# An adaLN block with a long convolution and two experts: filter poles in one run, filler matmuls between convolution and mixer, another order of three loads

## The chip, the cores and the metric

The kernel runs on one core of a Trainium2 chip. The metric is device time in microseconds for one execution, as the median of three runs. A profile of one execution shows when each engine worked and what it waited for. Names of engines as the profile has them: PE is TensorE's matmuls, PEld its weight loads, DVE VectorE, ACT ScalarE, POOL GpSimd, SP SyncE (which only issues transfers here), and a q behind a name means that engine's sequencer.

## The reference

Input x is 32 sequences of 256 rows of 128 numbers, all float32. Cut to what matters:

```
mod = silu(c) @ wmod                       # six rows of 128 for each sequence: sa ca ga sb cb gb
h   = layernorm(x) * (1 + ca) + sa
z   = rmsnorm(h) @ in_proj.T               # 384 columns, then a causal convolution of 3 taps: x2, x1, v
f   = sum over 16 poles of residues * exp(log_poles * t)      # a filter of 256 taps per channel
y   = (causal_conv(x1 * v, f) + x1 * v * D_skip) * x2
y   = y @ out_proj.T + h
zm  = rmsnorm(y)
x   = x + ga * (y + (gelu(zm @ l1.T) * (zm @ l2.T)) @ l3.T)
h   = layernorm(x) * (1 + cb) + sb
x   = x + gb * (relu(h @ sw1 + sb1) @ sw2 + shared bias + the one expert of two that the gate picks for this row)
```

ga and gb are held away from zero (at least 0.25 in size, sign kept).

## The kernel before, in words

Five instruction streams are written out by hand, one for each engine, and semaphores order them. The 8192 rows are worked on in 16 groups of 512 rows (two sequences, NG = 16). There are four stages.

**Setup and phase 1** (0 to 138 us). A pipeline of 20 steps; step s brings group s through the layernorm (DVE, with POOL's roots), group s-1 to its squares (ACT) and root (POOL), group s-2 through transposes and the projection (PE), group s-3 through taps, group s-4 into `xv`. Steps 0 to 3 are written out and have setup work between them, the rest is a loop. Setup makes the filter: ACT writes 16 tiles `decay[n]`, POOL 16 diagonal matrices `pole_diag[n]` (`pole_columns`, L1018), PE sums their products in `pole_sum` (`sum_poles`, L1120), 12 ahead of the first transposes and 4 in step 2. DVE copies the sum (`filter_rows`, L734) after step 3 and makes the other modulation rows (`other_modulations`, L714 to L727) after step 1. SP stores the modulation rows when `mod_ready` is up, loads the last 8 groups of x (2 MB, L402), `w_sb` and `l3_sb`, waits for `filt_d`, stores the filter (L425), and waits until it is stored. Only then does it load the modulation rows of group 4 (`load_mod1`, L410) and the filter's Toeplitz tiles, one of 1 MB a step (L413). PE waits for `filt_d` as well at the end of step 3, as the loads overwrite what `sum_poles` reads. A float32 matmul appears in the trace as two pieces.

**Convolution** (138.5 to 161.3 us). PE multiplies the Toeplitz tiles with `xv` (L1193); ACT and DVE move 16 tiles out of PSUM, SP stores each (`store_y`). DVE then sets the constants of the sorting (L766 to L774, the last of which sets `sorting_set`) and the low part of two weights (L761, `w_lo_s`).

**Mixer** (166 to 406 us). Another pipeline: step s multiplies y and x2 of group s (DVE `yx`, L873), projects them (PE L1251), adds h (DVE L924), takes squares (ACT L644), the root (POOL), norms and transposes (ACT L637, PE L1128), splits the result in a high and a low part (ACT L640, DVE L850) and, a step later, runs three matmuls for each of six tiles (PE L1204) with GELU (ACT L619) and product (DVE L857), and the projection back (PE L1221). Steps later come the second layernorm, the gate's score and an indirect store of the rows sorted by expert (POOL L1077). SP's `step(s)` loads y and x2 of group s+1 when `yx` of group s-1 is made, then ga, x, gb and the scale and shift rows of older groups. The rows of group 0 are loaded ahead of `step(0)`.

**Experts** (407 to 636 us). 17 tiles of 512 sorted rows, PE without pause.

Ahead of the mixer's first step PE waits for `w_in` and `sorting_set`, and in step 2 for `w_lo_s`. The functions that the diff touches and what calls them:

Of the kernel before, what the change touches and what calls it, by code (L numbers as in the profile page):

```python
# [57 lines left out]
def adaln_block(nc, x, setup, wmod, win, weights, downs, raw, l3w, row_list, out, batch, length, poles, ff, hidden):  # L58
# [28 lines left out]
    with ExitStack() as ctx:  # L87
# [127 lines left out]
        names = """down_in setup_in time_in wmod_in win_in raw_in ups_in w_in x_first x_in0 x_in1 x_in2 rows_in mod_out filt_out silu mod_mm mod01_ready mod01_out mod_bcast mod_a mod_b mod_ready  # L215
        half_set diag_s decay_done filt_mm filt_zero filt_sum filt_d win_scaled w_hi_s w_lo_s
        bn1 mvar1 veps1 rstd1_s cent_s h_s sumsq1_s meps1 rms1_s hnorm_s trh hT_s z_s zx2_s acc_s x2_s tap1 conv_s
# [88 lines left out]
        pole_sum = bank[4][:, 0:length]  # L306
        POLES_FIRST = 12

# [75 lines left out]
        def _(sp):  # L384
# [73 lines left out]
            sp.dma_start(y_now[0][:, :], y_dram.ap()[:, 0:GT]).then_inc(yx2_in[0], 16)  # L458
            load_xin(0, 0)
            load_ga(0, 0)  # L460
            load_cs(0, 0)

            def step(s):
                if s == 2:
                    sp.dma_start(raw_sb[:, 2 * ff:], raw[:, 2 * ff:]).then_inc(S["ups_in"], 16)
                    sp.dma_start(down_raw[:, :], downs).then_inc(S["down_in"], 16)
                if s + 1 < NG:
                    wait(sp, "yx_s", s)
                    for t, d in ((y_now, y_dram), (x2_now, x2_dram)):
                        sp.dma_start(t[(s + 1) % 2][:, :], d.ap()[:, ds((s + 1) * GT, GT)]).then_inc(yx2_in[(s + 1) % 2], 16)  # L470
                if 2 <= s <= NG:
                    wait(sp, "gay_s", s - 2)
                    wait(sp, "l3g_s", s - 2)
                    load_ga(s - 1, (s - 1) % 2)
                    wait(sp, "l3_mm", (s - 2) * SEQ)
                    load_xin(s - 1, (s - 1) % 2)
# [214 lines left out]
        def _(dve):  # L691
# [17 lines left out]
            dve.tensor_scalar(row(0), m[:, P:2 * P], 1.0, None, ALU.add)  # L709
            dve.tensor_copy(row(1), m[:, 0:P]).then_inc(S["mod01_ready"], 1)  # L710

            def other_modulations():
# [118 lines left out]
            def setup_part(s):  # L831
                if s == 0:
                    scale_win()
                elif s == 1:
                    other_modulations()
                elif s == 3:
                    filter_rows()

# [163 lines left out]
        def _(pool):  # L1002
# [17 lines left out]
            hold(pool, "setup_in", 16)  # L1020
            pole_columns(0, POLES_FIRST)

# [25 lines left out]
            def setup_part(s):  # L1048
                if s == 0:
                    pole_columns(POLES_FIRST, poles)  # L1050

# [52 lines left out]
        def _(pe):  # L1104
# [11 lines left out]
            def sum_poles(first, end):  # L1116
                for n in range(first, end):
                    pe.wait_ge(S["decay_done"], n + 1)
                    pe.wait_ge(S["diag_s"], n + 1)
                    i = pe.matmul(pole_sum, pole_diag[n], decay[n], start=n == 0, stop=n == poles - 1, skip_group_check=True)  # L1120
                return i

            sum_poles(0, POLES_FIRST)
            pe.wait_ge(S["win_scaled"], 2)
# [43 lines left out]
            def setup_part(s):  # L1168
                if s == 2:
                    sum_poles(POLES_FIRST, poles).then_inc(S["filt_mm"], 1)  # L1170
                elif s == 3:
                    pe.wait_ge(S["filt_d"], 1)
# [23 lines left out]


            pe.wait_ge(S["w_in"], 32)
            pe.wait_ge(S["sorting_set"], 1)
# [7 lines left out]
            def step(s, q, loop=False):  # L1207
# [38 lines left out]
                if has(s, 0, loop):  # L1246
# [3 lines left out]
                    for j in range(TILES):  # L1250
                        i = pe.matmul(bank[2][:, j * P:(j + 1) * P], yx[:, j * P:(j + 1) * P], W("out"), start=True, stop=True)  # L1251
                    i.then_inc(S["outp"], 1)
                if has(s, 2, loop):
                    gate_and_value(2, LB)
# [134 lines left out]
```

## Time and profile before

| | before |
|---|---|
| median of 3 runs | 637.42 us (635.0 to 638.98) |
| the profiled execution | 637.86 us, of it 636.0 us from the first to the last instruction |
| mean granted TensorE clock | 0.939 of full speed |
| PE busy | 534.3 us, 84% |
| DVE busy | 438.6 us, 69% |
| ACT, POOL busy | 374.5 us, 59%; 296.6 us, 47% |
| DMA | 108.80 MB, mean 171 GB/s |

Busy shares are means over the four stages. Phase 1 (from 50 us) and the experts are PE's, the mixer is shared by all, and the places where the stages meet are waits. TensorE's clock has two levels; the profile gives it as a share of 2.4 GHz, so that 0.50 is 1.2 GHz.

### The profile page before, as it was taken

How to read it: one execution, taken by the hardware profiler on the slowest of the kernel's cores; microseconds unless marked ns; L12 is line 12 of the kernel's file. 1: busy time of each engine (PE TensorE's matmuls, PEld its weight loads, DVE VectorE, ACT ScalarE, POOL GpSimd, SP SyncE). 2: the span in 40 equal slices, each digit the busy share in tenths (PEclk: the TensorE clock that was granted, in tenths of full speed). 3: DMA queues.
4: the chain of work that ended last, by engine and by line, in shares of the span. 5: the costliest groups of instructions: out<-in, count | busy, mean ns of one | idle time of the engine just before them, and what ended most of it. 6: DMA issues, size and time to landing. Idle time of an engine off the chain costs nothing.

```text
span 636.0 us, 11061 instructions
## 1 busy us (share of the span) xinstructions
PE 534.3 (84%) x2948; PEld 394.3 (62%) x2948; DVE 438.6 (69%) x1044; ACT 374.5 (59%) x898; POOL 296.6 (47%) x332
## 2 busy tenths in 40 slices
PE   6989999989288888778877774099999999999990
PEld 3544544547277676666665654078888888888870
DVE  3878888512248787888889886357776776777671
ACT  6567787742145454544554433078787787787770
POOL 7445455410025777766677666302234324324324
PEclk9999999989779797999999997589999999999996
DMA  7678677528765545566556542435545545546531
GB/s 198 190 244 280 210 221 230 205 87 270 241 229 119 145 143 166 151 203 179 149 162 159 157 101 87 137 110 175 172 161 188 183 151 188 190 140 199 174 116 33
DMA packets 92177, 108.80 MB, mean 171 GB/s; under 512 B 6273, under 2 KB 75281, under 8 KB 92145
## 3 DMA queue, kind: packets, MB, share of 16 engines
q1 hardware_dynamic: 81200, 84.52, 45.2%
q0 software_dynamic: 6272, 17.08, 7.5%
q10 hardware_dynamic: 4672, 6.82, 3.1%
q8 instruction: 15, 0.25, 0.2%
q14 instruction: 18, 0.14, 0.1%
HBM read 64.74 MB, written 25.76 MB: 142 GB/s over the span
## 4 chain that ended last, share of the span: by engine, by line
PE 52%; DVE 15%; POOL 12%; issue 9%; ACT 5%; DMA 4%; SPq 0%; POOLq 0%; DVEq 0%; ACTq 0%
PE bank L1204 17%; PE bank L1306 14%; PE bank L1138 10%; PE bank L1128 5%; POOL roots L1069 4%; PE bank L1193 4%; ACT cent L630 3%; DVE marks L897 2%; POOL sorted_rows L1077 2%; PE bank L1163 2%; DVE cent L879 2%; DVE rows L881 2%; DVE zT_lo L850 1%; DVE product L883 1%; DVE stats L867 1%
## 5 line engine op out<-in xcount | busy, mean ns | idle before, releaser
L1095 POOL DMA_INDIRECT out<-o_rows,dst x68 | 72.7, 1069 | 153.1 <-DVE dst L976 136.9
L953 DVE TENSOR_TENSOR hid_lo<-hid,hid_hi 128x512 fp32r<-128x512 f32 x136 | 92.9, 691 | 58.4 <-ACT hid_hi L667 34.7
L1138 PE MATMUL bank<-hT,win_taps 128*128 128x512 f32 (+2 forms) x192 | 87.3, 591 | 0.0
L1077 POOL DMA_INDIRECT sorted_rows<-rows,pos x64 | 72.3, 1130 | 23.6 <-issue 23.0
L619 ACT ACTIVATE mlp<-bank 112x512 f32<-112x512 f32 x48 | 28.7, 599 | 84.9 <-PE bank L1204 84.9
L1138 PEld LDWEIGHTS bank<-hT,win_taps 128*128 128x128 f32 x192 | 35.2, 190 | 38.2 <-issue 35.3
L1204 PE MATMUL bank<-zT_hi,w_hi 128*112 128x512 f32 x96 | 42.3, 440 | 19.6 <-issue 14.6
L1204 PE MATMUL bank<-h2T_hi,pick_up 128*128 128x512 f32 x136 | 56.2, 413 | 0.0
L1306 PE MATMUL bank<-hid_hi,pick_down 128*128 128x512 f32 x136 | 53.5, 396 | 0.6 <-DVE hid_lo L953 0.6
L1221 PE MATMUL bank<-l3g,mlp 112*128 112x128 f32 x384 | 50.1, 281 | 0.5 <-DVE mlp L857 0.5
L1221 PEld LDWEIGHTS bank<-l3g,mlp 112*128 112x128 f32 x384 | 45.8, 193 | 3.0 <-DVE mlp L857 1.4
L666 ACT ACTIVATE hid<-bank,w_sb 128x512 f32<-128x512 f32 x51 | 35.2, 690 | 8.7 <-PE bank L1204 4.1
L857 DVE TENSOR_TENSOR mlp<-bank,mlp 112x512 f32<-112x512 f32 x48 | 32.9, 688 | 10.5 <-PE bank L1204 8.9
L661 ACT ACTIVATE hid_hi<-hid 128x512 fp32r<-128x512 f32 x34 | 21.5, 632 | 31.2 <-DVE hid L987 31.2
L1204 PE MATMUL bank<-zT_lo,w_hi 128*112 128x512 f32 x96 | 39.3, 410 | 0.0
L1204 PE MATMUL bank<-zT_hi,w_lo 128*112 128x512 f32 x96 | 39.3, 409 | 0.0
L817 DVE SCALAR_TENSOR_TENSOR acc<-bank,cst,acc 128x510 f32<-128x510 f32 (+1 forms) x32 | 23.9, 748 | 21.5 <-ACT acc L577 20.9
L1084 POOL TENSOR_TENSOR l3g<-l_sb,ga_rows 112x384 f32<-112x384 f32 x32 | 31.6, 1012 | 15.3 <-PE bank L1221 15.0
L1251 PE MATMUL bank<-w_sb,yx 128*128 128x128 f32 x128 | 22.4, 329 | 16.5 <-DVE yx L873 12.1
L666 ACT ACTIVATE hid<-bank,pick_up 128x512 f32<-128x512 f32 x51 | 34.6, 679 | 2.3 <-PE bank L1204 1.1
L630 ACT ACTIVATE cent<-rows,nmr,roots 128x128 f32<-128x128 f32 x64 | 26.3, 482 | 15.6 <-POOL nmr L1072 15.6
L667 ACT ACTIVATE hid_hi<-bank,w_sb 128x512 fp32r<-128x512 f32 x51 | 34.8, 682 | 0.0
(170 smaller groups left out, 1355.5 us busy)
## 6 DMA issues: line engine op xcount, KB each, us to landing
rows<-sorted_rows SPq DMA_DIRECT2D x17, 514.0 KB
pick_up<-w_both SPq DMA_DIRECT2D x17, 514.0 KB, 3.0
pick_down<-w_both SPq DMA_DIRECT2D x17, 514.0 KB, 3.1
toep_middle<-filter SPq DMA_DIRECT2D x8, 1024.0 KB, 7.3
toep_front<-filter SPq DMA_DIRECT2D x6, 1024.0 KB, 6.9
rows<-sorted_rows SPq DMA_DIRECT2D x17, 256.0 KB, 3.2
gate_rows<-stage ACTq DMA_DIRECT2D x16, 256.0 KB, 4.4
convolved<-stage SPq DMA_DIRECT2D x16, 256.0 KB, 4.2
```

The source lines that it names most:

```text
L630: i = act.activation(cent[:, j * P:(j + 1) * P], row_part(rows[(q - 3) % 4], ROW, X1, X1 + P)[:, j, :], ACT.Identity, scale=rstd2[:, j:j + ...
L666: act.activation(ring(hid, k), UB[k % 4][:, :], ACT.Relu, bias=bias)
L667: act.activation(ring(hid_hi, k), UB[k % 4][:, :], ACT.Relu, bias=bias).then_inc(S["hid_hi_s"], 1)
L857: dve.tensor_tensor(m, UB[(2 * n + 1) % 4][0:FW, :], m, ALU.mult).then_inc(S["mlp_s"], 1)
L953: dve.tensor_tensor(ring(hid_lo, k), ring(hid, k), ring(hid_hi, k).bitcast(F32), ALU.subtract).then_inc(S["hid_lo_s"], 1)
L1077: pool.indirect_dma_start(sorted_dram.ap(), bass.IndirectOffsetOnAxis(ap=pos[q % 2][:, j:j + 1], axis=0), rows[q][:, j * ROW:(j + 1) * ROW ...
L1095: pool.indirect_dma_start(out, bass.IndirectOffsetOnAxis(ap=dst[parity][:, j:j + 1], axis=0), o_rows[parity][:, j * P:(j + 1) * P], None). ...
L1128: i = pe.transpose(dst[:, j * P:(j + 1) * P], src[:, j * P:(j + 1) * P], ident)
L1138: i = pe.matmul(by_sequence(dst[:, :])[:, :, lag:], win_taps[:, at:at + P], by_sequence(h[:, :])[:, :, 0:length - lag], start=lag == 0, st ...
L1204: i = pe.matmul(dst, w, x[:, :], start=first, stop=last)
L1221: i = pe.matmul(L3B[b][:, j * P:(j + 1) * P], mlp[:, n * GT + j * P:n * GT + (j + 1) * P], l3g[:, (b * FFC + n) * P:(b * FFC + n + 1) * P] ...
L1306: i = pe.matmul(DB[parity][:, :], w, ring(x, k), start=k == 0 and n == 0, stop=k == CHUNKS - 1 and n == 2)
```

## The change

It does four things. The order of the pole work is changed: POOL makes 5 diagonals before the first root and 6 after it, DVE makes 5 (counted by a new semaphore `diag_dve`), PE sums all 16 in one run, and `filter_rows` goes to step 1, ahead of `other_modulations`. PE gets filler matmuls of 128x433 that nobody reads (`stay_busy`, into bank 3, which is free then): nine ahead of the mixer, one after the projection of step 0, two after that of step 1. SP loads y and x2 of group 1 ahead of x, ga and the scale and shift rows of group 0. The late weights (`raw_sb` from 2*ff on, `down_raw`, 768 KB each) are loaded at the head of step 7 in the place of step 2.

```diff
-        POLES_FIRST = 12
+        POOL_FIRST, POOL_END = 5, 11
...
             sp.dma_start(y_now[0][:, :], y_dram.ap()[:, 0:GT]).then_inc(yx2_in[0], 16)
-            load_xin(0, 0)
-            load_ga(0, 0)
-            load_cs(0, 0)
-
             def step(s):
-                if s == 2:
+                if s == 7:
                     sp.dma_start(raw_sb[:, 2 * ff:], raw[:, 2 * ff:]).then_inc(S["ups_in"], 16)
                     sp.dma_start(down_raw[:, :], downs).then_inc(S["down_in"], 16)
                 if s + 1 < NG:
                     wait(sp, "yx_s", s)
                     for t, d in ((y_now, y_dram), (x2_now, x2_dram)):
                         sp.dma_start(t[(s + 1) % 2][:, :], d.ap()[:, ds((s + 1) * GT, GT)]).then_inc(yx2_in[(s + 1) % 2], 16)
+                if s == 0:
+                    load_xin(0, 0)
+                    load_ga(0, 0)
+                    load_cs(0, 0)
...
             dve.tensor_copy(row(1), m[:, 0:P]).then_inc(S["mod01_ready"], 1)
+            for n in range(POOL_END, poles):
+                dve.tensor_scalar(pole_diag[n], ident, C("residues")[:, n:n + 1], None, ALU.mult).then_inc(S["diag_dve"], 1)
...
                 elif s == 1:
+                    filter_rows()
                     other_modulations()
-                elif s == 3:
-                    filter_rows()
...
-            pole_columns(0, POLES_FIRST)
+            pole_columns(0, POOL_FIRST)
...
                 if s == 0:
-                    pole_columns(POLES_FIRST, poles)
+                    pole_columns(POOL_FIRST, POOL_END)
...
-            sum_poles(0, POLES_FIRST)
+            sum_poles(0, poles).then_inc(S["filt_mm"], 1)
...
             def setup_part(s):
-                if s == 2:
-                    sum_poles(POLES_FIRST, poles).then_inc(S["filt_mm"], 1)
-                elif s == 3:
+                if s == 3:
                     pe.wait_ge(S["filt_d"], 1)
...
+            pe.wait_ge(S["w_in"], 32)
+            pe.wait_ge(S["sorting_set"], 1)
+
+            def stay_busy(count):
+                spare_bank = bank[3]
+                width = min(cst.shape[1], spare_bank.shape[1])
+                for _ in range(count):
+                    pe.matmul(spare_bank[:, 0:width], ident, cst[:, 0:width], start=True, stop=True)
+
+            stay_busy(9)
+            pe.wait_ge(S["w_lo_s"], 1)
...
                     i.then_inc(S["outp"], 1)
+                    if isinstance(s, int) and s < 2:
+                        stay_busy(s + 1)
```

PE at the start, before. The first row is the broadcast of the first modulation rows, `toep_middle` stands for the poles, `hnorm` for the transposes of group 0 and then 1:

```order
L1112 MATMUL bank<-xv,cst 128x256 x4
L1120 MATMUL bank<-toep_middle 128x256 x12
L1128 MATMUL bank<-cst,hnorm 128x128 x4
L1163 MATMUL bank<-hT,win_x 128x512
L1138 MATMUL bank<-hT,win_taps 128x512
L1138 MATMUL bank<-hT,win_taps 128x2x255
L1138 MATMUL bank<-hT,win_taps 128x2x254
L1120 MATMUL bank<-toep_middle 128x256 x4
L1128 MATMUL bank<-cst,hnorm 128x128 x4
```

The same place of the changed kernel:

```order
L1113 MATMUL bank<-xv,cst 128x256 x4
L1124 MATMUL bank<-toep_middle 128x256 x16
L1132 MATMUL bank<-cst,hnorm 128x128 x4
L1167 MATMUL bank<-hT,win_x 128x512
L1142 MATMUL bank<-hT,win_taps 128x512
L1142 MATMUL bank<-hT,win_taps 128x2x255
L1142 MATMUL bank<-hT,win_taps 128x2x254
L1132 MATMUL bank<-cst,hnorm 128x128 x4
```

Four pole products moved from behind the projection of group 0 to ahead of its transposes; the number of products is the same.

PE where the convolution ends and the mixer begins, before (`toep_late` is the last convolution tile, `yx` the projection of groups 0 and 1, `znorm` the transposes of group 0):

```order
L1193 MATMUL bank<-toep_late,xv 32x256 x4
L1193 MATMUL bank<-toep_late,xv 32x128 x4
L1251 MATMUL bank<-w_sb,yx 128x128 x8
L1128 MATMUL bank<-cst,znorm 128x128 x4
L1204 MATMUL bank<-zT_hi,w_hi 112x512
```

The same place of the changed kernel:

```order
L1195 MATMUL bank<-toep_late,xv 32x256 x4
L1195 MATMUL bank<-toep_late,xv 32x128 x4
L1207 MATMUL bank<-cst 128x433 x9
L1264 MATMUL bank<-w_sb,yx 128x128 x4
L1207 MATMUL bank<-cst 128x433
L1264 MATMUL bank<-w_sb,yx 128x128 x4
L1207 MATMUL bank<-cst 128x433 x2
L1132 MATMUL bank<-cst,znorm 128x128 x4
L1217 MATMUL bank<-zT_hi,w_hi 112x512
```

Twelve filler matmuls (L1207) are new, in three places.

SP's transfers at the mixer's start, before:

```order
L458 DMA y_now<-convolved 128x512
L434 DMA xin<-x 128x4x128
L437 DMA ga_rows<-modulation 128x2x128
L440 DMA cs_rows<-modulation 128x2x256
L470 DMA y_now<-convolved 128x512
L470 DMA x_now<-gate_rows 128x512
L470 DMA y_now<-convolved 128x512
L470 DMA x_now<-gate_rows 128x512
L465 DMA raw_t<-raw 128x1536
L466 DMA down_raw<-downs 128x1536
```

The same place of the changed kernel:

```order
L458 DMA y_now<-convolved 128x512
L466 DMA y_now<-convolved 128x512
L466 DMA x_now<-gate_rows 128x512
L434 DMA xin<-x 128x4x128
L437 DMA ga_rows<-modulation 128x2x128
L440 DMA cs_rows<-modulation 128x2x256
L466 DMA y_now<-convolved 128x512
L466 DMA x_now<-gate_rows 128x512
```

The pair of group 1 went ahead of three loads of group 0, and the two late weights left this place (they stand ahead of the pair of group 8 now).

## Rows read from the trace of the kernel before

**Rows 1.** The page: the chain that ended last, share of the span.

```profile
PE 52%; DVE 15%; POOL 12%; issue 9%; ACT 5%; DMA 4%; SPq 0%; POOLq 0%; DVEq 0%; ACTq 0%
```

**Rows 2.** Timeline of PE, 0 to 60 us: start, us, what [idle before <-releaser].

```profile
11.79 7.61 PE L1120 MATMUL bank<-toep_middle 128*128 128x256 f32 x24
...
24.05 1.89 PE L1120 MATMUL bank<-toep_middle 128*128 128x256 f32 x8
...
34.87 0.65 PE L1128 MATMUL bank<-cst,hnorm 128*128 128x128 f32 x4 [2.50 <-DVE toep_front L736]
...
41.79 0.60 PE L1128 MATMUL bank<-cst,hnorm 128*128 128x128 f32 x4
...
49.20 0.65 PE L1128 MATMUL bank<-cst,hnorm 128*128 128x128 f32 x4 [0.38 <-ACT hnorm L562]
```

**Rows 3.** Timeline of DVE, 18 to 41 us.

```profile
20.43 0.27 DVE L714 TENSOR_SCALAR xv<-bank 32x128 f32<-32x128 f32 x1
...
22.44 0.48 DVE L727 SCALAR_TENSOR_TENSOR xv<-xv 32x128 f32<-32x128 f32 x2
...
33.92 0.41 DVE L734 COPY toep_front<-bank 128x256 f32<-128x256 f32 x1
...
40.41 0.80 DVE L779 SCALAR_TENSOR_TENSOR res<-res,mv,mod 128x128 f32 x1 [0.86 <-DMA mod<-modulation]
```

**Rows 4.** Timeline of SP, 0 to 60 us (transfers as they are issued).

```profile
23.49 0.73 SPq L402 DMA_DIRECT2D res<-x  x1
24.27 4.94 SPq L422 DMA_DIRECT2D w_sb<-weights  x1
...
34.55 0.34 SPq L425 DMA_DIRECT2D filter<-toep_front  x1
36.44 0.38 SPq L410 DMA_DIRECT2D mod<-modulation  x1
```

**Rows 5.** Transfers issued from 20 to 40 us: KB (of one piece), us to landing.

```profile
res<-x SPq DMA_DIRECT2D x1, 0.5 KB, 10.0
```

**Rows 6.** Timeline of DVE, 160 to 176 us.

```profile
162.56 0.16 DVE L774 TENSOR_SCALAR b_relu<-w_sb 128x8 f32<-128x8 f32 x1
...
169.04 0.69 DVE L873 TENSOR_TENSOR yx<-y_now,x_now 128x512 f32<-128x512 f32 x1 [3.50 <-DMA y_now<-convolved]
...
174.57 0.69 DVE L873 TENSOR_TENSOR yx<-y_now,x_now 128x512 f32<-128x512 f32 x1 [1.92 <-DMA x_now<-gate_rows]
```

**Rows 7.** Timeline of PE, 166 to 185 us, and below one row from 204 us.

```profile
169.88 2.05 PE L1251 MATMUL bank<-w_sb,yx 128*128 128x128 f32 x8 [8.67 <-DVE yx L873]
...
177.18 1.06 PE L1128 MATMUL bank<-cst,znorm 128*128 128x128 f32 x4
...
204.48 1.14 PE L1251 MATMUL bank<-w_sb,yx 128*128 128x128 f32 x8
```

**Rows 8.** The chain that ended last in order of time: start, us, what.

```profile
66.80 0.86 PE bank L1163 x2
...
138.52 22.73 PE bank L1193 x512
...
179.75 2.87 PE bank L1204 x6
```

**Rows 9.** Stretches: length, PE busy, granted clock, DMA share, GB/s.

```profile
136.00:137.00 1.00, 0.00 (x0) 1.00 0.00 0
139.00:140.00 1.00, 1.00 (x20) 0.54 0.37 75
166.00:166.50 0.50, 0.00 (x0) 0.89 0.00 0
```

**Rows 10.** Timelines of SP and DVE in step 7, and the landing of a late weight.

```profile
240.59 0.47 SPq L470 DMA_DIRECT2D y_now<-convolved  x1
...
251.69 0.68 DVE L873 TENSOR_TENSOR yx<-y_now,x_now 128x512 f32<-128x512 f32 x1
...
raw_t<-raw SPq DMA_DIRECT2D x1, 768.0 KB, 7.2
```

More of the change, by code:

```diff
@@ L215, in adaln_block @@
         names = """down_in setup_in time_in wmod_in win_in raw_in ups_in w_in x_first x_in0 x_in1 x_in2 rows_in mod_out filt_out silu mod_mm mod01_ready mod01_out mod_bcast mod_a mod_b mod_ready
-        half_set diag_s decay_done filt_mm filt_zero filt_sum filt_d win_scaled w_hi_s w_lo_s
+        half_set diag_s diag_dve decay_done filt_mm filt_zero filt_sum filt_d win_scaled w_hi_s w_lo_s
         bn1 mvar1 veps1 rstd1_s cent_s h_s sumsq1_s meps1 rms1_s hnorm_s trh hT_s z_s zx2_s acc_s x2_s tap1 conv_s
@@ L1118, in sum_poles @@
                     pe.wait_ge(S["decay_done"], n + 1)
-                    pe.wait_ge(S["diag_s"], n + 1)
+                    if n < POOL_END:
+                        pe.wait_ge(S["diag_s"], n + 1)
+                    else:
+                        pe.wait_ge(S["diag_dve"], n + 1 - POOL_END)
                     i = pe.matmul(pole_sum, pole_diag[n], decay[n], start=n == 0, stop=n == poles - 1, skip_group_check=True)
                 return i
-            sum_poles(0, POLES_FIRST)
+            sum_poles(0, poles).then_inc(S["filt_mm"], 1)
             pe.wait_ge(S["win_scaled"], 2)
```

## The prediction, made blind

> **What bounds the kernel now.** The page's chain shares come first: PE has 52% of the chain that ended last, DVE 15%, POOL 12% [rows 1]. So a change that is not about the long PE stages pays only at a junction, where PE waits. The change touches two junctions, and PE's own timeline shows both. In the filling of phase 1, PE waits 2.50 us at 34.87 for the filter on DVE and 0.38 us at 49.20 for `hnorm` [rows 2]; from there to 138 us it is busy without a gap, so everything there moves by what PE's step at 49.20 moves, and by nothing else. Between convolution and mixer PE waits 8.67 us for the first `yx` at 169.88 [rows 7], and comes back slow. The rest of the mixer runs in rounds of about 13.3 us through POOL, ACT and DVE, and the experts run on PE; neither is edited apart from two transfers.
>
> **Part 1, the filter.** PE's pole products: the first 24 pieces (12 products) take 7.61 us from 11.79 to 19.40, the last 8 take 1.89 us at 24.05 [rows 2]. In one run all 16 end at about 19.4 + 1.8 = 21.2. DVE's five diagonals fit in its idle time ahead of the first layernorm rows, since POOL's root came later there than DVE; that root now comes some 1.8 us earlier, but PE is in the poles until 21.2 whatever POOL does, so this gains nothing by itself. PE's total up to the second transposes is the same.
>
> What is gained is the wait of 2.50 us on `filt_d`. What is late next? SP's queue. Between the store of the modulation rows and the store of the filter stand the load of the last x rows, issued at 23.49, and `w_sb`, whose issue alone took 4.94 us as the queue was full [rows 4]; the x rows landed 10.0 us after issue [rows 5], at 33.5. The filter's store was issued at 34.55 and done at 36.44, and then the rows of group 4 were loaded [rows 4], for which DVE waited until 40.41 [rows 3]. That DVE wait, by way of group 5's root, made `hnorm` late at 49.20. In the changed kernel DVE waits for PE's poles until 21.2, copies the filter (0.63 us, from 33.92 to SP's 34.55 [rows 3, 4]) and only then makes the other modulation rows, which took 2.5 us from 20.43 to 22.92 [rows 3]. They end at 21.2 + 0.6 + 2.5 = 24.3, which is 1.3 us later than before, and the x load behind them is 1.3 us later too: landed at about 34.9. The filter's store is issued at about 31.2, behind those 2 MB. If it drains in its turn, it is done 1.2 to 1.4 us behind x, at 36.1 to 36.3, where it was done at 36.44. **Gain 0.1 to 0.3 us**, plus a few tenths since DVE's rows of group 4 no longer run beside POOL's product: I take 0.4.
>
> Two bounds around that. If the store did not queue behind x, it would be done at 33.1, and the next limit is PE itself. Its step 4 then starts at about 34.2, not at 34.87, as the poles delay the first squares on ACT and with them `hnorm` of group 1 by about 1.1 us; steps without a wait are 41.79 - 34.87 = 6.92 us [rows 2], so step 6 starts at 34.2 + 13.8 = 48.0 to 48.1, and the gain is 1.1. On the other side, if x lands later than I think, the loss is half a microsecond. Range -0.5 to +1.1.
>
> The Trainium skill, DMA: Bandwidth & Descriptors, section Queues, rings and completion order, says that each DMA engine takes the descriptors of one ring in ring order. By that the store stays behind x and the term is near 0.2; without it 1.1. The landing times above agree with ring order.
>
> **Part 2, the filler ahead of the mixer.** A projection of 512 float32 columns takes 0.86 us [rows 8], so one of 433 takes 0.86 x 433 / 512 = 0.72 us at the high clock. Nine take 6.5 us. They may start when DVE has set its last constant, at 162.56 + 0.16 = 162.7 [rows 6], 1.5 us behind the convolution's end (138.52 + 22.73 = 161.25 [rows 8]); they end at 169.2. The first projection waited for `yx`, at 169.04 + 0.69, until 169.88 [rows 6, 7]: the filler is hidden, with 0.6 us to spare. Were the clock low from 162.7, it would end at 175.7. But the granted clock fell only at about 166 (0.89 over the half microsecond from 166.0), 4.8 us behind the last matmul [rows 9]. So the filler starts fast, and PE is fast at 169.88. The projection takes 1.14 us in place of 2.05 [rows 7], and `y2` of group 0 is 0.9 us earlier.
>
> **Part 3, group 1's rows earlier.** `yx` of group 1 waited for `x_now` until 174.57 [rows 6], behind x, ga and shift rows (640 KB) in SP's queue. With 512 KB in front of it in place of 1152 KB, at the 200 to 300 GB/s of that stretch, it lands near 171.5, before DVE is free of `y2` at 171.7. So `yx` of group 1 is made at 171.75, its projection runs from 172.5 to 173.6, and the two fillers behind it (1.4 us) end at 175.0, ahead of anything that PE has to do. Before, that projection ended at 177.4 and held up the transposes of group 0, which stand behind it at 177.18 [rows 7]; their input had been ready 4.3 us after `y2` of group 0. Now `y2` is done at 171.7, the input at 176.0, the transposes are done at 176.6, both ACT and DVE splits at 178.1, and the first tile starts at 178.25 in place of 179.75 [rows 8]. **Gain 1.5 us.**
>
> **Part 4, the clock behind that.** Between 175.0 and 178.25 PE has only 0.6 us of work. Ahead of the convolution a like pattern, idle from 135.7 to 138.5 but for 0.63 us, let the clock fall at 139.5 [rows 9]. So I expect it to fall again at about 179, and to be back 3.5 to 4 us later, as before: PE's six pieces at 179.75 took 2.87 us [rows 8] and would take 1.6 if fast (2.87 x 1.14 / 2.05). With the clock low I take 0.2 us of gain for the stretch before the fall; with the clock high it is 1.6 us, projection included. In this stretch PE sets the pace until 189, so both reach the end.
>
> **Part 5, the late weights in step 7.** No wait of the mixer's first rounds but the one of `x_now` names a DMA, so taking the two loads from step 2 frees nothing else. In step 7 they stand ahead of `y_now` of group 8, issued at 240.59 and needed at 251.69 [rows 10]. That transfer lands some 5.3 us after issue; the issue of the two weights adds 1.2 us, and their 1.5 MB 4 to 5 us. It lands at 251 to 252. I take zero, with up to 3 us of loss.
>
> **Sum.** 0.4 + 1.5 + 0.2 = 2.1 us off the profiled execution's 637.86, which is 0.44 us above the median of 637.42: the forecast is 637.42 - 2.1 = **635.3 us**.
>
> **The rivals.** *A, the forecast:* the clock falls again at 179. 40%. *B, the clock stays high through the entry:* the filler of steps 0 and 1 is enough. For it speaks that pauses of 1.5 us in the mixer left the clock alone, against it the fall at 139.5. It gives 637.42 - 0.4 - 1.5 - 1.6 = 633.9. 30%. *C, the clock falls inside the filler,* as 1.5 us are idle at its head: five of its 18 pieces of 0.36 us take double, it ends near 171, the first projection is 1.1 us late but fast, the entry gains 0.3 and the sum is 636.7. 12%. *D, the late weights hit step 7,* and this is slower than before: `yx` of group 8 waits 3 us, as the weight that took 7.2 us to land [rows 10] competes with the indirect stores of that round; it decides against the change once `yx` is more than 2.1 us late, and gives 635.3 + 3 = 638.3. 12%. *E, more than 1%:* a clock that stays high in the mixer's later rounds too, and a gain of 1.1 in phase 1. Rounds with a low clock were only some 0.5 us longer than others, so more than 6.4 us is hard to reach. 6%.
>
> The Trainium skill, TensorE: Matmul & The Clock Gate, Part 1, says that the throttled state is the default and activity releases it, and that the point of change differs between runs of one kernel. By that rule A, B and C are in part a matter of phase, so the same kernel may show 633.9 in one run and 636.7 in another. The trace of one execution can't show it.
>
> **How the numbers follow.** Faster by over 1% means under 631.0, slower means over 643.8; within 1% is about what a measurement of this kernel can't tell from no change, as its three runs spread over 4 us. E gives faster 6%; A, B, C and most of D lie within 1%, 91%; a late weight that stalls several rounds is the remaining 3%. The range leaves out E and the far end of D: from 633.9 less the 0.7 that phase 1 may add and about 1 us of scatter, 632.2, to D's 638.3.
>
> **What would show it.** PE's wait on `filt_d` is gone, and DVE's wait for `mod` of group 4 ends near 40.2; if it ends before 39.5, ring order did not hold. `mod_ready` is later by 1.3 us. The filler runs from 162.7 to 169.2 with a granted clock of 1.00; the first projection takes 1.1 us; `yx` of group 1 starts near 171.8 without a DMA wait; the first tile starts 1.5 us earlier relative to the convolution's end; the clock falls near 179 (A) or not (B). In step 7 `yx` of group 8 names no DMA. I am wrong in kind if PE's filler runs at the low clock and delays the projection, or if a wait on SP's moved loads appears.

## The result, and the profile after

| | before | after |
|---|---|---|
| median (20 runs each) | 637.11 us (635.0 to 639.11) | 633.8 us (629.16 to 638.05) |
| ratio to before | | 0.995, 95% interval 0.9932 to 0.9968 |
| the profiled execution | 637.86 us, span 636.0 | 634.07 us, span 632.2 |
| mean granted TensorE clock | 0.939 | 0.967 |
| PE busy | 534.3 us | 534.0 us |

The forecast was 635.3 us with a range of 632.2 to 638.3. The change takes 3.3 us off, half a per cent: within 1%, inside the range, and close to rival B (633.9) rather than to the forecast itself. Ratios and intervals are worked out over all runs of both kernels, so they are not exactly the quotient of two medians. PE is busy as long as before although it computes 24 filler pieces more, as fewer pieces run at the low clock.

Both spans can be cut at the same four places. The start of the convolution moved by 0.1 us the wrong way (138.52 to 138.62). From there to the first tile of the mixer it is 39.59 us where it was 41.23: 1.64 us gained. From the first tile to the next load of scale and shift rows (`cs_rows` in the timeline of SP: 199.91 before, 196.66 after) it is 18.45 us where it was 20.16: 1.71 us gained. The rest of the mixer (207.40 for 207.56 us) and the experts (228.14 for 228.53) give 0.55. These five add to the 3.8 us between the spans.

**Phase 1.** PE's timeline after; columns are start, us, what, and in brackets the idle time before with its releaser. They answer to [rows 2].

```profile
11.73 9.56 PE L1124 MATMUL bank<-toep_middle 128*128 128x256 f32 x32
21.13 0.60 PE L1132 MATMUL bank<-cst,hnorm 128*128 128x128 f32 x4
...
34.13 0.65 PE L1132 MATMUL bank<-cst,hnorm 128*128 128x128 f32 x4 [0.71 <-ACT hnorm L562]
...
41.49 0.66 PE L1132 MATMUL bank<-cst,hnorm 128*128 128x128 f32 x4 [0.28 <-ACT hnorm L562]
...
49.32 0.66 PE L1132 MATMUL bank<-cst,hnorm 128*128 128x128 f32 x4 [0.75 <-ACT hnorm L562]
```

The wait of 2.50 us on the filter is gone. Three smaller waits on `hnorm`, 1.74 us together, stand in its place, and the step that had begun at 49.20 begins at 49.32. The queue of SP and the rows of group 4 on DVE show why; they answer to [rows 3, 4].

```profile
24.94 0.73 SPq L402 DMA_DIRECT2D res<-x  x1
25.71 5.11 SPq L422 DMA_DIRECT2D w_sb<-weights  x1
...
31.36 0.43 SPq L425 DMA_DIRECT2D filter<-toep_front  x1
36.35 0.38 SPq L410 DMA_DIRECT2D mod<-modulation  x1
```

```profile
21.33 0.42 DVE L736 COPY toep_front<-bank 128x256 f32<-128x256 f32 x1 [2.95 <-PE bank L1124]
...
40.27 1.85 DVE L781 SCALAR_TENSOR_TENSOR res<-res,mv,mod 128x128 f32 x4 [1.13 <-DMA mod<-modulation]
```

```profile
filter<-toep_front SPq DMA_DIRECT2D x1, 192.0 KB, 5.0
```

The filter is copied 12.6 us earlier than in [rows 3], but its store is issued only 3.2 us earlier, since SP stands for 5.11 us in the issue behind x. It then lands 5.0 us after its issue (third fence, the list of transfers issued from 30 to 33 us), where it had been done 1.9 us after it. So the rows of group 4 are loaded at 36.35 instead of 36.44.

**Between convolution and mixer.** PE after, answering to [rows 7, 8].

```profile
162.97 6.78 PE L1207 MATMUL bank<-cst 128*128 128x433 f32 x18 [1.67 <-DVE b_relu L776]
169.87 1.13 PE L1264 MATMUL bank<-w_sb,yx 128*128 128x128 f32 x8
170.84 0.89 PE L1207 MATMUL bank<-cst 128*128 128x433 f32 x2
172.38 1.16 PE L1264 MATMUL bank<-w_sb,yx 128*128 128x128 f32 x8 [0.65 <-DVE yx L874]
173.37 1.62 PE L1207 MATMUL bank<-cst 128*128 128x433 f32 x4
176.05 0.66 PE L1132 MATMUL bank<-cst,znorm 128*128 128x128 f32 x4 [1.06 <-ACT znorm L637]
178.21 0.46 PE L1217 MATMUL bank<-zT_hi,w_hi 128*112 128x512 f32 x1 [1.50 <-DVE zT_lo L851]
```

The idle 8.67 us ahead of the first projection are filled but for 1.67, the projections take 1.13 and 1.16 us instead of 2.05, and no pause up to the first tile is longer than 1.50. On DVE the second and third `yx` answer to [rows 6]: the second names no DMA any more, the third now waits for one.

```profile
171.65 0.68 DVE L874 TENSOR_TENSOR yx<-y_now,x_now 128x512 f32<-128x512 f32 x1
...
175.90 1.17 DVE L874 TENSOR_TENSOR yx<-y_now,x_now 128x512 f32<-128x512 f32 x1 [1.63 <-DMA x_now<-gate_rows]
```

That new wait is ahead of a projection (at 179.67) that PE reaches only behind the six pieces of the first tile, so nobody waits for it. The granted clock, the third figure behind PE's busy time, decides what follows. First after, then before, which stood at 0.50 there:

```profile
179.00:180.00 1.00, 1.00 (x7) 1.00 0.21 52
180.00:181.00 1.00, 1.00 (x9) 1.00 0.56 176
```

```profile
180.00:181.00 1.00, 1.00 (x3) 0.50 1.13 348
```

PE's pieces per microsecond say the same as the clock column: nine in the microsecond from 180 after, three before.

**Step 7.** The late weights, the first of them shown below, stand ahead of `y_now` and `x_now` of group 8 on SP (timeline of SP, list of transfers, timeline of DVE; they answer to [rows 10]).

```profile
236.98 0.47 SPq L461 DMA_DIRECT2D raw_t<-raw  x1
```

```profile
x_now<-gate_rows SPq DMA_DIRECT2D x1, 256.0 KB, 10.2
```

```profile
248.70 0.69 DVE L874 TENSOR_TENSOR yx<-y_now,x_now 128x512 f32<-128x512 f32 x1 [2.50 <-DMA x_now<-gate_rows]
```

`yx` waits 2.50 us for the transfer, as rival D had it, but the two rounds around it, from one load of `cs_rows` to the next, take 14.16 and 11.78 us, 25.94 together, no more than two rounds of about 13.3. The wait costs nothing that this trace shows; late_at_2 below tests it.

### The profile page after: what moved, and what is told of

The parts are those of the page before. It is cut to its first block, busy times and chain, and to the rows that moved or that the text cites. A ratio compares the mean times of both kernels' runs of the same rounds, so it can differ in the third digit from the quotient of the medians.

```text
span 632.2 us, 11111 instructions
## 1 busy us (share of the span) xinstructions
PE 534.0 (84%) x2972; PEld 390.2 (62%) x2972; DVE 440.2 (70%) x1049; ACT 374.5 (59%) x898; POOL 292.6 (46%) x327
## 4 chain that ended last, share of the span: by engine, by line
PE 55%; DVE 13%; POOL 12%; issue 10%; ACT 4%; DMA 3%; SPq 1%; POOLq 0%; DVEq 0%; ACTq 0%
PE bank L1217 16%; PE bank L1321 14%; PE bank L1142 10%; POOL roots L1070 5%; PE bank L1132 5%; PE bank L1195 4%; ACT cent L630 3%; DVE marks L898 2%; DVE rows L882 2%; DVE cent L880 2%; POOL sorted_rows L1078 2%; PE bank L1167 2%; DVE zT_lo L851 2%; PE bank L1124 2%; DVE product L884 1%
## 5 line engine op out<-in xcount | busy, mean ns | idle before, releaser
L1217 PE MATMUL bank<-zT_hi,w_hi 128*112 128x512 f32 x96 | 40.3, 420 | 21.2 <-issue 14.9
L661 ACT ACTIVATE hid_hi<-hid 128x512 fp32r<-128x512 f32 x34 | 21.5, 632 | 31.2 <-DVE hid L988 31.2
L1217 PE MATMUL bank<-zT_lo,w_hi 128*112 128x512 f32 x96 | 37.9, 395 | 0.0
L1217 PE MATMUL bank<-zT_hi,w_lo 128*112 128x512 f32 x96 | 37.9, 395 | 0.0
L1085 POOL TENSOR_TENSOR l3g<-l_sb,ga_rows 112x384 f32<-112x384 f32 x32 | 31.7, 1015 | 13.3 <-PE bank L1234 13.0
L667 ACT ACTIVATE hid_hi<-bank,pick_up 128x512 fp32r<-128x512 f32 x51 | 34.7, 681 | 0.0
```

What stands on the lines that cost most here:

```text
L667: act.activation(ring(hid_hi, k), UB[k % 4][:, :], ACT.Relu, bias=bias).then_inc(S["hid_hi_s"], 1)
L1085: i = pool.tensor_tensor(l3g[:, b * FFC * P:(b + 1) * FFC * P].rearrange("p (n c) -> p n c", c=P), l3_sb[:, :].rearrange("p (n c) -> p n c ...
L1217: i = pe.matmul(dst, w, x[:, :], start=first, stop=last)
```

## The experiments

All ratios are to the kernel before, timed on the same chip beside it (637.0 to 637.3 us in the three sets of runs), with the 95% interval. Kernels of different sets are compared by their ratios and not by their medians. The marks come from one profiled execution of each, and one execution can differ from its kernel's median by several microseconds: the convolution's start; from there to the first tile; from there to the next load of `cs_rows`.

| kernel | median us (runs) | ratio | conv. start | to first tile | to next cs_rows |
|---|---|---|---|---|---|
| before | 637.2 (23) | | 138.52 | 41.23 | 20.16 |
| after | 633.8 (20) | 0.995 | 138.62 | 39.59 | 18.45 |
| poles_only | 637.15 (12) | 0.9982 [0.996, 1.0004] | 138.19 | 41.96 | 19.79 |
| entry_only | 634.97 (12) | 0.9951 [0.9927, 0.9975] | 138.44 | 39.35 | 18.45 |
| no_filler | 637.33 (12) | 0.9991 [0.997, 1.0012] | 138.61 | 41.17 | 20.19 |
| old_order | 638.42 (12) | 1.0006 [0.9984, 1.0028] | 138.99 | 44.07 | 18.44 |
| nine_only | 635.92 (12) | 0.9976 [0.9951, 1.0002] | 134.93 | 40.07 | 20.11 |
| late_at_2 | 633.85 (6) | 0.9943 [0.9922, 0.9964] | 138.19 | 39.41 | 18.44 |
| store_first | 633.27 (6) | 0.9912 [0.9881, 0.9944] | 137.66 | 39.50 | 19.50 |
| warm_start | 630.28 (6) | 0.9891 [0.9868, 0.9913] | 134.75 | 39.21 | 18.45 |
| warm_store | 630.76 (6) | 0.9904 [0.9869, 0.9938] | 135.47 | 39.25 | 18.43 |
| entry_warm | 636.17 (12) | 0.9979 [0.996, 0.9997] | 140.85 | 40.54 | 18.46 |
| before_warm | 639.28 (12) | 1.0029 [1.0014, 1.0044] | 140.37 | 41.33 | 20.05 |

### The two halves: the filter part alone, and all but the filter part

poles_only is the kernel before with the first of the four edits. It was expected so:

> The kernel before with the filter part alone (5 and 6 diagonals on GpSimd, 5 on VectorE, one run of 16 products, filter rows in step 1). Theory: the filter is ready at 22 us but its store still lands behind the 2 MB of x, near 36.3 us, so TensorE's step at 49.2 us stays where it was, the convolution begins at 138.5 us within 0.3, and the time is that of the kernel before, 637 us. Rival: the part gives the 1 us that a removed 2.5 us wait seems to promise and something in the changed kernel's entry took it back; then the convolution begins at 137.5 us and the time is 636 us.

entry_only is the changed kernel with that edit taken back (cut to TensorE's part of it):

```diff
-            sum_poles(0, poles).then_inc(S["filt_mm"], 1)
+            sum_poles(0, POLES_FIRST)
...
-                if s == 3:
+                if s == 2:
+                    sum_poles(POLES_FIRST, poles).then_inc(S["filt_mm"], 1)
+                elif s == 3:
                     pe.wait_ge(S["filt_d"], 1)
```

> The changed kernel with the filter part undone (12 and 4 diagonals on GpSimd, products in two runs, filter rows in step 3). Theory: the filter part gives nothing at the usual start, so the time is within 0.7 us of 633.8, a little above it because the rare runs with an early clock (below) gain less. Rival: the filter part has a share of 1 us and more; then 635.

poles_only's interval takes in 1, and entry_only's ratio of 0.9951 is that of the whole change, 0.995. So the gain is made between convolution and mixer, and the filter part alone is worth nothing that can be told from noise. The median of entry_only, 634.97, lies where the rival had it (635), so a share of up to 1 us for the filter part is not ruled out by the times; the convolution's start (138.44, and 138.62 with the filter part) shows none. The profiled execution of entry_only took 631.29 us, 3.7 less than its median, though its convolution started at the usual time: 2.4 us of that lie behind the last mark, where it has 433.2 us and the changed kernel's execution 435.5. Why is not known. The filter part comes back below in another company.

### Filler and load order apart

no_filler leaves out both calls of `stay_busy` and keeps the new order of loads:

```diff
-            stay_busy(9)
...
-                        stay_busy(s + 1)
+                        pass
```

> The changed kernel without all twelve filler matmuls. Theory: TensorE is at the low clock at 169.9 us, the first projection takes 2.05 us, the rows of group 1 are still in time, so the second projection follows near 172.8 us and also takes 2.05 us; the first tile (six pieces) starts near 179.1 us in place of 178.2 and takes 2.9 us in place of 1.5; time 2.0 to 2.8 us above the changed kernel, about 636 us. Rival: the order of the loads gives all and the clock nothing; then the time is within 0.5 us of 633.8.

old_order keeps the filler and loads ga, x and shift rows of group 0 first again:

```diff
+            load_xin(0, 0)
+            load_ga(0, 0)
+            load_cs(0, 0)
...
-                if s == 0:
-                    load_xin(0, 0)
-                    load_ga(0, 0)
-                    load_cs(0, 0)
```

> The changed kernel with group 0's x, ga and shift rows again ahead of group 1's y and x2; fillers and all else as changed. Theory: the fast clock at 169.9 us is what moves the first tile, the order of the loads adds little: the second projection starts near 174.8 us in place of 172.4, the transposes of group 0 follow it near 176.2 in place of 176.05, the first tile starts near 178.4 in place of 178.2; time within 0.5 us of the changed kernel's 633.8, unless the longer pause from 171.7 to 174.8 us lets the clock fall, which costs 1.5 us more. Rival, from the prediction: the order of the loads is worth the most of the 1.5 us; then the first tile starts near 179.3 and the time is 635.

nine_only keeps the nine ahead of the mixer and leaves out those behind the projections:

```diff
-                        stay_busy(s + 1)
+                        pass
```

> The changed kernel with the nine fillers ahead of the mixer, but without the one and the two behind the first projections. Theory: the clock is high at 169.9 us, but between 171 and 178.2 TensorE works 1.8 of 7.2 us, so the clock falls before the first tile, whose six pieces take 2.9 us; time 1.4 us above the changed kernel, about 635.2 us. Rival: the nine alone keep the clock high; then the first six pieces take 1.5 us and the time is that of the changed kernel, 633.8 us.

Neither the loads without the filler nor the filler without the loads gives anything that can be told from noise: 0.9991 and 1.0006, both intervals around 1. no_filler took 637.3 us where 636 was expected. PE of no_filler:

```profile
170.06 2.04 PE L1263 MATMUL bank<-w_sb,yx 128*128 128x128 f32 x8 [8.77 <-DVE yx L874]
173.49 2.08 PE L1263 MATMUL bank<-w_sb,yx 128*128 128x128 f32 x8 [1.38 <-DVE yx L874]
177.16 1.11 PE L1132 MATMUL bank<-cst,znorm 128*128 128x128 f32 x4 [1.59 <-ACT znorm L637]
179.78 0.74 PE L1216 MATMUL bank<-zT_hi,w_hi 128*112 128x512 f32 x1 [1.50 <-DVE zT_lo L851]
```

The second projection ends at 175.6, well ahead of the transposes, and still the transposes start at 177.16, where the kernel before had 177.18. They wait for `znorm`, which hangs on the first projection: that one is slow, and then the transposes are slow too. With a slow first projection, earlier rows of group 1 do not move the first tile at all (41.17 us for 41.23). PE of old_order:

```profile
169.76 1.13 PE L1264 MATMUL bank<-w_sb,yx 128*128 128x128 f32 x8 [0.34 <-DVE yx L874]
170.72 0.89 PE L1207 MATMUL bank<-cst 128*128 128x433 f32 x2
176.05 2.08 PE L1264 MATMUL bank<-w_sb,yx 128*128 128x128 f32 x8 [4.44 <-DVE yx L874]
177.92 3.09 PE L1207 MATMUL bank<-cst 128*128 128x433 f32 x4
180.81 0.75 PE L1132 MATMUL bank<-cst,znorm 128*128 128x128 f32 x4
183.06 0.46 PE L1217 MATMUL bank<-zT_hi,w_hi 128*112 128x512 f32 x1 [1.50 <-DVE zT_lo L851]
```

Here the first projection is fast, but PE then waits 4.44 us for the late rows of group 1. The clock falls in that pause, the projection and the filler behind it run at 1.2 GHz, and the two fillers that took 1.62 us take 3.09 and stand in front of the transposes, which start at 180.81. The filler has become the bound: the first tile is 44.07 us behind the convolution's start. By then the clock has risen again, which is why the next stretch is the fast one, 18.44 us. This kernel missed its expectation, 633.8 us or 1.5 more should the clock fall, as that left out the filler that stands behind the second projection. Its runs lie between 633.02 and 639.66 us, so what this one execution shows need not hold for all.

nine_only (expected 635.2 us, measured 635.92) shows that the clock can fall without any long pause. Its convolution happened to start early (of which below), so read differences. PE and the granted clock:

```profile
166.20 1.13 PE L1264 MATMUL bank<-w_sb,yx 128*128 128x128 f32 x8 [0.78 <-DVE yx L874]
168.71 2.08 PE L1264 MATMUL bank<-w_sb,yx 128*128 128x128 f32 x8 [1.38 <-DVE yx L874]
```

```profile
168.00:169.00 1.00, 0.29 (x1) 0.66 0.89 189
170.00:171.00 1.00, 0.78 (x4) 0.50 1.02 344
```

From the filler's end at 165.4 to the second projection at 168.71 PE has 1.13 us of work, its longest pause is 1.38 us, and the clock falls at about 168.3 (0.66 over the microsecond from 168). The filler behind the projection, 0.89 us of it, is what the changed kernel has there in addition. In nine_only the stretch behind the first tile is the slow one, 20.11 us. In the last column of the table eleven of the thirteen kernels have one of two values, 18.43 to 18.46 with the clock high behind the first tile and 20.05 to 20.19 with it low; so the clock is worth 1.6 to 1.7 us there. The other two fit: in poles_only (19.79) the clock is back 2.9 us behind the start of the first tile and not 3.7 as in the kernel before, and in store_first (19.50) the clock is high, but one product on POOL (`nmr`, at 192.26) took 1.24 us, for 0.20 in the changed kernel. All seven kernels with the twelve fillers and the new order of loads have the clock high there in their profiled execution, so it is not the luck of one.

### The late weights, and the place of the filter's store

late_at_2 loads the late weights in step 2 again:

```diff
-                if s == 7:
+                if s == 2:
```

> The changed kernel with the two late weights at the head of step 2, where they were. Theory: VectorE's wait of 2.5 us for the rows of group 8 is gone, but it cost nothing, as the rounds on either side of it took together no longer than others; the entry is as in the changed kernel with the first tile at 178.2; time within 0.5 us of 633.8. Rival: the wait cost 1 to 2 us, the time is 632.3. Second rival: in step 2 the two weights delay the rows of groups 2 and 3, VectorE waits there, and the time is 635.

It gives 0.9943; the whole change's 0.995 lies in its interval. `yx` of group 8 no longer waits in its trace, and the two rounds take 26.32 us, for 25.94 with the wait. So the place in step 7 costs nothing that can be told from noise.

store_first issues the filter's store ahead of the modulation rows' and of x:

```diff
+            sp.wait_ge(S["filt_d"], 1)
+            sp.dma_start(filt_dram.ap(), filt_p).then_inc(S["filt_out"], 16)
             sp.wait_ge(S["mod_ready"], 1)
...
-            sp.wait_ge(S["filt_d"], 1)
-            sp.dma_start(filt_dram.ap(), filt_p).then_inc(S["filt_out"], 16)
             sp.wait_ge(S["filt_out"], 16)
```

> The changed kernel with the filter's store issued ahead of the other modulation rows' store and the last 2 MB of x, and the wait for its landing where it was. Theory: the modulation rows of group 4 are issued near 31.4 us and land with x near 36 us, VectorE waits for no transfer at 40.3 us, TensorE's step 6 starts near 48.3 us in place of 49.3, the convolution begins at 137.6 us, time 1.0 us below the changed kernel, about 632.8 us. Rival: the roots and squares of groups 3 and 4 hold that step, whatever SyncE does; then the convolution begins within 0.3 us of 138.6.

The timeline of its SP, and the landing from the list of transfers:

```profile
21.91 0.35 SPq L406 DMA_DIRECT2D filter<-toep_front  x1
...
31.60 0.38 SPq L412 DMA_DIRECT2D mod<-modulation  x1
```

```profile
filter<-toep_front SPq DMA_DIRECT2D x1, 192.0 KB, 1.9
```

The same 192 KB land in 1.9 us instead of 5.0, the rows of group 4 are issued 4.8 us earlier, and the convolution starts 0.96 us earlier. That is near the upper bound that Part 1 had worked out (1.1), and PE's step 6 starts at 48.34, where the theory had 48.3. Its ratio, 0.9912, is below the whole change's 0.995, but the intervals overlap, and two of its six runs lie 3 us below the others (629.7 us), for which no trace is at hand; so the times alone don't show the 1 us.

### The clock at the start

The changed kernel's runs spread over 9 us, twice as wide as before's 4. One source of that is the start (entry_only's execution, above, shows that there are others). nine_only's profile differed from after's where their codes are the same: PE's 32 pole pieces took 7.17 us from 10.15, where after took 9.56 from 11.73, and its convolution started 3.7 us earlier. The pieces of the changed kernel, by form, from 12 to 15.7 us and from 16 to 22 us (busy us, mean ns of one):

```profile
L1124 PE MATMUL bank<-toep_middle 128*128 128x256 f32 x9 | 4.2, 652 | 0.0
```

```profile
L1124 PE MATMUL bank<-toep_middle 128*128 128x256 f32 x23 | 5.6, 400 | 0.0
```

The pieces ahead of the poles, between 9 and 12.5 us, in the changed kernel and then in nine_only:

```profile
L1113 PE MATMUL bank<-xv,cst 32*128 32x256 f32 x7 | 3.2, 629 | 0.0
```

```profile
L1113 PE MATMUL bank<-xv,cst 32*128 32x256 f32 x6 | 1.5, 374 | 0.0
```

TensorE came to its high clock at about 16.5 us in the changed kernel's execution (a pole piece takes 616 ns in the half microsecond before that and 379 from 17 us on). In nine_only's these earlier pieces, the first of them at 8.23 us, are fast already, so it was high by then. In the seven other profiled executions without early matmuls it came between 16 and 17.5 us. warm_start asks for it earlier: eight matmuls on a tile of ones while PE waits for its first data.

```diff
+            dve.memset(accv[:, :], 1.0).then_inc(S["warm_set"], 1)
...
+            pe.wait_ge(S["warm_set"], 1)
+            for _ in range(8):
+                pe.matmul(bank[1][:, 0:P], accv[:, 0:P], accv[:, P:2 * P], start=True, stop=True)
```

> The changed kernel with eight 128x128 matmuls on a tile of ones from about 1 us on, before TensorE's first work at 4.7 us; nobody reads them. Theory: in the run whose clock rose near 10 us the pole products ended at 17.2 us in place of 21.1 and the convolution began 3.7 us earlier, since in the changed kernel everything in phase 1 hangs on the end of the products. With TensorE busy from 1 us the clock is high by 8 us in each run, the convolution begins near 135.0 us, and the time is 3 us below the changed kernel, 630.8 us. Rival: the clock rises as late as before, or the queue of SyncE holds phase 1 anyway; then the time is 633.8.

630.28 us, and the runs lie within 628.61 to 631.79. PE of warm_start:

```profile
9.53 7.17 PE L1128 MATMUL bank<-toep_middle 128*128 128x256 f32 x32
16.63 0.63 PE L1136 MATMUL bank<-cst,hnorm 128*128 128x128 f32 x4
```

Three more kernels ask what this needs. warm_store has warm_start's and store_first's edit:

> The changed kernel with both additions: eight matmuls on a tile of ones before TensorE's first own work, and the filter's store issued ahead of the modulation rows' store. Theory that the two gains are separate (the start clock moves the end of the pole products from 21.1 to about 17.5 us, worth 3.5; the store queued ahead of x's second group is worth 1.0 to 1.8 at the start of the convolution): median 628.5 to 629.5 us, filter store landing in about 2 us, convolution starting near 134, first tile near 173. Rival, that they share one cause (an earlier end of the products gets the store ahead of the 2 MB by itself): the same as with the matmuls alone, 630.3, and the same convolution start of 135.

entry_warm is entry_only with the eight matmuls, before_warm the kernel before with them:

> The entry part (filler, order of loads) with the old filter code and the eight early matmuls. Theory that an early clock is worth much only where the convolution's start hangs on the end of the pole products in one run: with twelve products early and four in step 2 the start is set by step 3 of the conversion of x and by the store behind it, so the matmuls give less than the 3.5 us that they gave in the changed kernel: 632.5 to 634.5 us. Rival, that the early clock is worth its full 3.5 us here too (the whole of phase 1 hangs on TensorE either way): 631.0 to 631.6.

> The kernel before with the eight early matmuls alone. If the gain belongs to the start clock and not to the change: 633.5 to 634 us against 637.1, convolution starting near 135. If it needs the filter in one run: 635.5 to 637. If the entry's clock still falls (nothing of the entry is changed here), the first tile stands 41.2 us behind the start of the convolution in either case, as before.

warm_store brought nothing on top: 0.9904 against 0.9891, the rival's number, but not for the rival's reason. In warm_start the store is still issued behind x, at 27.61, and takes 4.9 us to land; in warm_store it takes 3.1. But in warm_store's profiled execution the granted clock was 0.50 from 10 to 13.5 us, the pole pieces took 8.86 us, and the transposes behind them began at 18.52, for 16.63 in warm_start. From there to the convolution it is 116.95 us, for 118.12 in warm_start, so the early store did give 1.2 us in this execution and the clock took more. Its runs spread to 634.39. The early matmuls bring an early clock in all four traces that have them, but in this one it did not last; whether the two gains add up in the median stays open.

entry_warm and before_warm missed by more than either theory: without the filter in one run the early matmuls do not help less, they cost 2.0 us against the kernel before (interval 1.0014 to 1.0044). entry_warm's ratio is above entry_only's too, 0.9979 and 0.9951, though these intervals overlap; its convolution starts at 140.85, for 138.44. PE of before_warm shows why:

```profile
9.82 5.45 PE L1124 MATMUL bank<-toep_middle 128*128 128x256 f32 x24
18.86 1.08 PE L1132 MATMUL bank<-cst,hnorm 128*128 128x128 f32 x4 [3.59 <-ACT hnorm L562]
20.63 2.07 PE L1167 MATMUL bank<-hT,win_x 128*128 128x512 f32 x2 [0.69 <-ACT hT L566]
22.50 3.85 PE L1142 MATMUL bank<-hT,win_taps 128*128 128x512 f32 x6
```

```profile
17.00:18.00 1.00, 0.00 (x0) 0.95 1.04 311
18.00:19.00 1.00, 0.14 (x1) 0.50 0.95 279
```

The 24 pieces are through 4.1 us earlier than in [rows 2], but `hnorm` is not: POOL makes twelve diagonals before the first root. PE pauses for 3.59 us, the clock falls at 18 us, and the first transposes, projection and taps run at 1.2 GHz until 24 to 25 us. The taps' six pieces take 3.85 us for 2.73. What the clock gave the poles the pause took from the first group: the second pole pieces start at 26.18, for 24.05 in [rows 2], the step behind the filter's wait at 36.72, for 34.87, and phase 1 ends 1.85 us later. In warm_start POOL makes five diagonals before the root and PE has 32 pieces, so the transposes follow at 16.63 without a wait. Beside the early matmuls the filter part, worth nothing by itself, is worth the step from entry_warm's 0.9979 to warm_start's 0.9891, 5.6 us of 637.

## Why the prediction was right in sign and range, and where it missed

**Part 1, filter, forecast 0.4, measured 0** (138.62 for 138.52; poles_only 0.9982 with 1 in the interval). The mechanism of the queue held step by step: x issued at 24.94 (forecast 24.8), store at 31.36 (31.2), group 4's rows at 36.35 (36.1 to 36.3), DVE's wait until 40.27. The mis-sized term is the "few tenths" added for DVE's rows no longer running beside POOL's product: POOL's product still ran from 39.92 to 41.18, beside the rows, which took 1.85 us from 40.27 on, and `hnorm` was late at 49.32 all the same. The rule cited there from the Trainium skill, DMA: Bandwidth & Descriptors, Queues, rings and completion order, gave 0.2 and was nearer than the sum's 0.4. The traces agree with it: 5.0 us to land behind x in the changed kernel, 1.9 ahead of it in store_first.

**Part 2, filler hidden, projection 1.14 us: right.** 162.97 to 169.75, then 1.13 us. Of the 0.6 us to spare nothing was left: `yx` was made at 169.72, and the projection at 169.87 waited for nothing.

**Part 3, group 1's rows earlier, forecast 1.5, measured 1.64: the chain right, the gain booked to the wrong edit.** `yx` of group 1 started at 171.65 (forecast 171.75), the transposes' input came at 176.05 (176.0), the first tile at 178.21 (178.25). But the prediction puts the gain down to the loads, and no_filler has the loads and not the gain. What brings it is the fast first projection of Part 2 (2.05 to 1.13 us), by which the transposes start 1.1 us earlier, and the fast transposes (1.06 to 0.66, 0.4), both of which are the clock. That the second projection held the transposes up was worth next to nothing: in no_filler it ends 1.59 us ahead of them, and they start at 177.16 for 177.18. The order of the loads counts only beside a fast first projection: without it the second projection starts at 176.05, just when the transposes could start, and behind a pause of 4.44 us in which the clock is lost (old_order). How much of old_order's loss is the order and how much the clock is not separated.

**Part 4, the clock behind that, forecast 0.2, measured 1.71: the step that failed.** The prediction took a fall at 179 from the pattern ahead of the convolution. The clock stayed high. The text had priced this as rival B with 1.6 us, at 30%. The pattern was a poor neighbour: there PE was idle from 135.7 to 138.5 but for 0.63 us, while between 173 and 178 no pause was over 1.5 us. (The prediction's first paragraph has PE busy without a gap up to 138, which is not so; and the fall in [rows 9], 0.54 over the microsecond from 139, is at 139.1 and not 139.5.) Nor does the pattern always lose the clock: in the profiled executions of the thirteen kernels it fell there, or within a microsecond behind, in nine and stayed high in four (old_order, nine_only, store_first, entry_warm). So the basis of the step was a single execution. With this term in place, 637.42 - 0 - 1.64 - 1.71 = 634.1, for 633.8 measured.

**Part 5, late weights, forecast 0: right**, though `yx` of group 8 did wait on its DMA, for 2.50 us, which the prediction had named as a sign of being wrong, with up to 3 us of loss. The mixer's rounds hid it, as late_at_2 bears out.

The prediction put a difference between executions on the clock's phase, with the Trainium skill, TensorE: Matmul & The Clock Gate, Part 1. Such a difference showed up at the start of the kernel, where the prediction had not looked: the clock was high by 8.2 us in one execution and at about 16.5 in another. The Trainium skill says in the same Part 1 that this ramp is below 1% of a typical span. The traces agree: the 3.7 us by which the convolution's start differs are 0.6% of 634. It is still more than the whole change.

## What to carry to other kernels

Two edits that are worth nothing alone can be worth 3 us together (here 0.9991 and 1.0006 alone, 0.9951 together) when both serve one condition, here that TensorE keeps its clock; so measure each half alone and both together before calling either useless or useful. Filler matmuls paid here only where they left no long pause; behind the one that was left in old_order they ran at the low clock themselves and held up the work behind them. Before speeding up a stage on TensorE, ask what it waits for next: in before_warm the faster poles made a longer pause, and the fall of the clock in it cost more than the poles had given. And a fall seen in one execution is no rule: look at the same place in several.

## What the runs showed of the hardware that was not expected

The granted clock in the profile is no proof at the start of a span. For the changed kernel it says 1.00 where a piece takes 652 ns and not 379:

```profile
11.70:14.00 2.30, 2.30 (x6) 1.00 0.20 60
```

The duration of a known piece is the better witness there.

The moment at which the clock first rises differs between executions of the same instructions by some 8 us (by 8.2 in nine_only, about 16.5 in the changed kernel), and where the first stage hangs on TensorE this moved the start of the convolution by 3.7 us. Of the nine profiled executions without early matmuls only nine_only's was early; with eight matmuls from 1.43 us on, all four had the high clock by 6.7 us, and one of them lost it again from 10 to 13.5 us.

A low clock in the mixer's later rounds cost nearly nothing: warm_start has 17 us of it between 200 and 260 us and the changed kernel none, and from the last mark to the first transposes of the experts they took 210.30 and 210.40 us. That POOL, ACT and DVE set the pace there is inferred from this.
